# Two attention layers on one core: the scaled query weights of layer 1, by GpSimd from a spread row in place of TensorE products with diagonal matrices

### Which function is being tuned?

```python
def layer0(x):                       # per image
    q, k, v = x @ wq + bq, x @ wk + bk, x @ wv + bv
    attn = softmax(q @ k.T * C ** -0.5)
    return (attn @ v) @ wp + bp + x

def layer1(x):
    h = group_norm(x, gamma, beta)   # per image: x * a + b, with a, b per channel
    q, v, k = split(h @ w_qkv + b_qkv)
    attn = softmax(scale * q @ k.T)
    return (attn @ v) @ w_out + b_out + x
```

### Which lines change?

For each pair the SyncE queue stores `gn_a` (two columns of 128 numbers) to DRAM once the shifts are ready, and reads it back so that all 128 partitions hold both rows. The folded matrix is made transposed to before; GpSimd multiplies it with the spread row into `fold_a`, in SBUF, and ScalarE and VectorE scale and split this as they did the PSUM product. The "Me" uses and `diag` are gone. The multiplication and its readers stand in slots 29, 34, 44 and 49.

```diff
-            put(fold_at, 0, "Me", pair, 0)
+            scaled_at[fold_at], scaled_at[fold_at + TILES - 3] = (pair, 0), (pair, 1)
...
-            put(fold_at + TILES, 0, "Me", pair, 1)
...
-        foldT = sb("foldT", [P, P])
-        diag = [sb(f"diag{i}", [P, P]) for i in range(PAIR)]
+        fold = sb("fold", [P, P])
+        a_rows = nc.dram_tensor("a_rows", [B // PAIR, PAIR, P], F32).ap()
+        a_all = sb("a_all", [P, PAIR, P])
+        fold_a = sb("fold_a", [P, P])
...
+            def spread_factors(pair):      # SyncE
+
+                sp.wait_ge(shift_ready, pair + 1)
+                sp.dma_start(a_rows[pair].rearrange("e p -> p e"), gn_a[:], allow_slow_non_contiguous=True
+                             ).then_inc(a_stored, 16)
+                sp.wait_ge(a_stored, 16 * (pair + 1))
+                if pair:
+                    sp.wait_ge(fold_a_ready, PAIR * pair)
+                sp.dma_start(a_all[:], a_rows[pair].partition_broadcast(P)).then_inc(a_spread, 16)
+
             for b in range(2, B):
                 load_image(b)
+            for pair in range(B // PAIR):
+                spread_factors(pair)
             for i, g in enumerate(outs):
...
+                if n in scaled_at:             # GpSimd
+                    pair, e = scaled_at[n]
+                    k = PAIR * pair + e
+                    pool.wait_ge(*freed(("fold", 1, 0)))
+                    pool.wait_ge(a_spread, 16 * (pair + 1))
+                    if k:
+                        pool.wait_ge(me_ready, k)
+                    nc.gpsimd.tensor_tensor(fold_a[:], fold[:], a_all[:, e, :], ALU.mult).then_inc(fold_a_ready, 1)
                 if n in weights_at:
...
-                            pool.wait_ge(*freed(("Me", pair - 1, e)))
...
-                        nc.gpsimd.tensor_scalar(diag[e][:], ident[:], gn_a[:, e:e + 1], None, ALU.mult
-                                                ).then_inc(w_ready, 1)
...
-                elif kind == "Me":             # ScalarE, at the end of evacuate()
-                    act.wait_ge(shift_ready, s + 1)
-                    nc.scalar.activation(m_hi[1 + c][:], tiles[:, 0, :], ACT.Copy, scale=gn_a[:, c:c + 1]
-                                         ).then_inc(aux_hi, 1)
...
+                if n in scaled_at:             # ScalarE, in the loop of slots behind the aux uses
+                    pair, e = scaled_at[n]
+                    act.wait_ge(fold_a_ready, PAIR * pair + e + 1)
+                    nc.scalar.activation(m_hi[1 + e][:], fold_a[:], ACT.Copy, scale=gn_a[:, e:e + 1]
+                                         ).then_inc(me_hi_ready, 1)
...
-                    nc.vector.scalar_tensor_tensor(m_lo[1 + c][:], tiles[:, 0, :], gn_a[:, c:c + 1],
-                                                   m_hi[1 + c][:].bitcast(F32), ALU.mult, ALU.subtract
-                                                   ).then_inc(freed(use)[0], 1)
...
+                if n in scaled_at:             # VectorE
+                    pair, e = scaled_at[n]
+                    dve.wait_ge(me_hi_ready, PAIR * pair + e + 1)
+                    nc.vector.scalar_tensor_tensor(m_lo[1 + e][:], fold_a[:], gn_a[:, e:e + 1],
+                                                   m_hi[1 + e][:].bitcast(F32), ALU.mult, ALU.subtract
+                                                   ).then_inc(me_ready, 1)
...
-                    last = nc.tensor.matmul(tiles[:, 0, :], wqkT[1][:, 1, :], wqkT[1][:, 0, :], start=True, stop=True)
-                elif kind == "Me":             # TensorE
-                    pe.wait_ge(*freed(("fold", 1, 0)))
-                    pe.wait_ge(w_ready, 2 * (PAIR * s + c) + 1)
-                    last = nc.tensor.matmul(tiles[:, 0, :], foldT[:], diag[c][:], start=True, stop=True)
+                    last = nc.tensor.matmul(tiles[:, 0, :], wqkT[1][:, 0, :], wqkT[1][:, 1, :], start=True, stop=True)
...
                     if l:
-                        pe.wait_ge(*freed(("Me", b // PAIR, b % PAIR)))
+                        pe.wait_ge(me_ready, b + 1)
```

More of the change, by code:

```diff
@@ L114, in two_layers_of_attention @@
     dots_at = {}
+    scaled_at = {}
     V_PARTS = 3
@@ L159, in two_layers_of_attention @@
     outs = [aux_at[k][1] for k in aux_order if aux_at[k][0] == "o"]
-    both = ("q", "v", "wvp", "Me")
+    both = ("q", "v", "wvp")
     hi_number = {use: i for i, use in enumerate(aux_at[k] for k in aux_order
@@ L319, in two_layers_of_attention @@
         w_ready = sem("w_ready")
+        a_stored = sem("a_stored")
+        a_spread = sem("a_spread")
+        fold_a_ready = sem("fold_a_ready")
+        me_hi_ready = sem("me_hi_ready")
+        me_ready = sem("me_ready")
         bias_step = sem("bias_step")
@@ L581, in evacuate @@
                 elif kind == "fold":
-                    nc.scalar.activation(foldT[:], tiles[:, 0, :], ACT.Copy, scale=-1.0).then_inc(freed(use)[0], 1)
-                elif kind == "Me":
-                    act.wait_ge(shift_ready, s + 1)
-                    nc.scalar.activation(m_hi[1 + c][:], tiles[:, 0, :], ACT.Copy, scale=gn_a[:, c:c + 1]
-                                         ).then_inc(aux_hi, 1)
+                    nc.scalar.activation(fold[:], tiles[:, 0, :], ACT.Copy, scale=-1.0).then_inc(freed(use)[0], 1)
                 elif kind == "q":
@@ L910, in make_aux @@
                 elif kind == "v":
-                    pe.wait_ge(w_ready, 2 * (b + 1))
+                    pe.wait_ge(w_ready, b + 1)
                     pe.wait_ge(*freed(("bias2", b // PAIR, 0)))
```

### What did one profiled run look like?

The page is one execution under the profiler, slowest core; times in us unless marked ns, Lnnn a source line. Parts: engine busy times, 40 slices in busy tenths (PEclk is TensorE's granted clock), DMA queues, the critical chain, the costliest instruction groups (busy, mean ns, idle before and its releaser), DMA issues.

```text
span 282.8 us, 4532 instructions
## 1 busy us (share of the span) xinstructions
PE 278.5 (98%) x1585; PEld 237.9 (84%) x1585; DVE 229.4 (81%) x425; ACT 178.1 (63%) x331; POOL 82.8 (29%) x127
## 2 busy tenths in 40 slices
PE   8999999999999999999999999999999999999995
PEld 7888888888888888887888888888888888888894
DVE  1899878798788998988887898869688687869962
ACT  2698666756766765675666847466576657566641
POOL 1888406705365056701102015410100101010000
PEclk9999999999999999999999999999999999999999
DMA  6211231110010100101010010120201121012312
GB/s 169 54 39 26 52 36 41 37 39 0 1 37 3 37 4 9 29 2 37 0 39 0 0 38 3 36 41 12 64 2 37 37 37 41 0 37 40 53 33 65
DMA packets 12613, 8.97 MB, mean 32 GB/s; under 512 B 2672, under 2 KB 11632, under 8 KB 12592
## 3 DMA queue, kind: packets, MB, share of 16 engines
q0 software_dynamic: 1680, 3.96, 6.8%
q1 hardware_dynamic: 10480, 4.66, 6.5%
q10 hardware_dynamic: 432, 0.07, 0.1%
HBM read 6.56 MB, written 2.13 MB: 31 GB/s over the span
## 4 chain that ended last, share of the span: by engine, by line
PE 98%; ACT 0%; issue 0%; DVE 0%
PE scores L967 32%; PE y L1010 30%; PE pT L985 20%; PE aux L930 4%; PE aux L914 3%; PE aux L909 2%; PE aux L846 1%; PE scores L935 1%; PE scores L1010 1%; PE aux L840 1%; PE pT L840 1%; PE aux L896 0%; PE aux L902 0%; PE aux L891 0%; PE aux L875 0%; ACT o_tok L566 0%
## 5 line engine op out<-in xcount | busy, mean ns | idle before, releaser
L792 DVE TENSOR_SCALAR_CACHE_REDUCE nscores<-scores,c_all 128x1024 f32<-128x1024 f32 x64 | 82.0, 1281 | 23.6 <-PE scores L967 22.6
L620 ACT ACTIVATE pT_hi<-pT 128x512 fp32r<-128x512 f32 x128 | 69.3, 595 | 26.2 <-PE pT L985 25.3
L806 DVE TENSOR_TENSOR pT_lo<-pT,pT_hi 128x512 fp32r<-128x512 f32 x128 | 82.0, 682 | 2.9 <-ACT pT_hi L620 2.7
L626 ACT ACTIVATE probs<-nscores,neg_max 128x1024 f32<-128x1024 f32 x64 | 74.0, 1156 | 1.6 <-DVE nscores L792 1.4
L985 PE MATMUL pT<-ident,probs 128*128 128x128 f32 x512 | 66.8, 273 | 0.0
L985 PEld LDWEIGHTS pT<-ident,probs 128*128 128x128 f32 x512 | 59.0, 142 | 5.2 <-issue 0.6
L1010 PE MATMUL y<-pT_hi,v_hi 128*128 128x512 f32 (+1 forms) x128 | 54.6, 427 | 0.0
L967 PE MATMUL scores<-r_hi,q_hi 128*128 128x512 f32 x128 | 51.8, 405 | 0.0
L967 PE MATMUL scores<-r_lo,q_hi 128*128 128x512 f32 x128 | 50.7, 396 | 0.0
L967 PE MATMUL scores<-r_hi,q_lo 128*128 128x512 f32 x128 | 50.3, 394 | 0.0
L1010 PE MATMUL y<-pT_lo,v_hi 128*128 128x512 f32 (+1 forms) x128 | 49.5, 387 | 0.0
(11 more groups left out here) (166 smaller groups left out, 295.6 us busy)
## 6 DMA issues: line engine op xcount, KB each, us to landing
inv_all<-inv_rows POOLq DMA_DIRECT2D x15, 256.0 KB, 4.5
x_in<-in_x_dram SPq DMA_DIRECT2D x8, 256.0 KB, 3.8
out_dram<-o_tok SPq DMA_DIRECT2D x7, 256.0 KB, 2.4
out_dram<-o_tok SPq DMA_DIRECT2D x2, 128.0 KB, 1.8
inv_rows<-inv_sum POOLq DMA_DIRECT2D x15, 2.0 KB, 8.8
w_in<-in_L_conv_w_qkv_dram SPq DMA_DIRECT2D x1, 192.0 KB, 3.3
w_in<-in_L_conv_wq_dram ACTq DMA_DIRECT2D x1, 64.0 KB, 3.0
w_in<-in_L_conv_wk_dram SPq DMA_DIRECT2D x1, 64.0 KB, 3.1
```

The source lines that it names most:

```text
L620: nc.scalar.activation(pT_hi[g % 2][:, PER * half:PER * (half + 1), P * q:P * (q + 1)], pT[half][:], ACT.Copy).then_inc(pT_hi_ready[half], 1)
L626: nc.scalar.activation(probs[n % PBUFS][:], nscores[n % 2][:], ACT.Exp, scale=-1.0, bias=neg_max[:, n:n + 1], accum_out=row_sum[:, n:n + 1 ...
L792: nc.vector.tensor_scalar(nscores[n % 2][:], scores[n % 2][:], c_all[:, n:n + 1], None, ALU.subtract, ALU.min, accum_out=neg_max[:, n:n + ...
L806: nc.vector.tensor_tensor(pT_lo[g % 2][:, rows, cols], pT[half][:], pT_hi[g % 2][:, rows, cols].bitcast(F32), ALU.subtract).then_inc(pT_lo ...
```

### How long did it take before?

| what | before |
|---|---|
| time, median of 3 runs | 284.18 us (284.08 to 284.41) |
| profiled execution: its own time | 284.58 us |
| profiled execution: span | 282.8 us |
| TensorE matmul (PE) busy | 278.5 us, 98% |
| VectorE (DVE) busy | 229.4 us, 81% |
| ScalarE (ACT) busy | 178.1 us, 63% |
| GpSimd (POOL) busy | 82.8 us, 29% |
| the chain that ended last, PE's share | 98% |

### What happened to the run time?

Slower: a run takes 4.3% more time than it did.

| what | before | after |
|---|---|---|
| time, median of 4 runs each | 284.19 us (284.08 to 284.41) | 296.28 us (296.1 to 296.4) |
| ratio, 95% interval | 1 | 1.0428 (1.0413 to 1.0442) |
| span of the profiled execution | 282.8 us | 294.3 us |
| mean granted TensorE clock | 1.000 | 0.982 |
| TensorE busy | 278.5 us, 98% | 278.9 us, 95% |

The kernel became 12.1 us slower. The forecast was 283.3 us, with a range that ended at 285.4 us.

The account below looks back on a forecast made before the run. TensorE, busy for 98% of the span, was taken to bound the kernel. Four removed products save 0.9 us and ScalarE waits no longer than before: 284.18 - 0.9 = 283.3 us, between 282.8 and 285.4.

Parts of the forecast that it names:

- four products with a diagonal matrix: On TensorE, the removed products of the folded matrix cost 0.22 us each, 0.9 us for four, expected to show whole.
- GpSimd's multiplications: On GpSimd, four 128x128 multiplications replace four diagonal builds, at about 0.3 to 0.4 us each.
- the moved reads: On ScalarE and VectorE, which were said to keep their work; no time was added for them.
- the sum of the trip: SyncE queue, factors to multiplication: store and spread take about 6 to 7 us, within some 8.9 us available.
- The way that the prediction named for the other side: Scattered store takes 8.8 us, ScalarE goes on 3.8 us late, twice; about 290.9 us; slower by over 0.2%: chance 0.20.

### Why was the prediction wrong?

**The cause.** The kernel lost 12.1 us because ScalarE and VectorE stand, in program order, for a round trip of the factors through DRAM that takes 20.4 us in the first pair of images and 12.8 us in the second. The program has some 9 us for it before ScalarE goes on later than in the kernel before, and some 11 us before TensorE runs dry (an estimate: the trip less TensorE's idle time is 10.8 us in the first pair, 11.5 us in the second). TensorE ran dry for 9.6 and 1.3 us, and behind the first of the two it worked at half its clock for some microseconds. With the first multiplication of each pair reading a row that lay ready, and all else in place, the kernel took 283.37 us against 284.07 us before. From there to the changed kernel the spans differ by 12.8 us (281.5 to 294.3). The two idle stretches are 10.9 us of it, the low clock about 2. From the small products ahead of the first idle stretch (their first start, 122.95) to the scores behind it (138.28) the changed kernel took 15.3 us, the one without the wait 3.6 us (123.30 to 126.89): 11.7 us, of which 9.6 us are the idle time and some 2.1 us the work done at the low clock.

**What held.** The prediction said that four products with a diagonal matrix cost TensorE 0.22 us each, together 0.9 us, and that this would show whole once nothing waits. The kernel without the wait was 0.70 us faster than before, by its interval 0.5 to 1.05 us. It also put nothing in its sum for GpSimd's multiplications and the moved reads, and with all of them in place that kernel shows no loss. A multiplication took 0.45 to 0.48 us, a little more than the 0.3 to 0.4 us of its estimate.

**What failed: the sum of the trip.** The prediction took a store of 256 numbers for about as fast as a column load of 128 on the same queue, 2.5 us, and a spread of 128 KB for no slower than a load of 256 KB, 3.8 us, together 6 to 7 us. The store took 7.7 us. The likeness of the queue misled it: the trace already had a store to DRAM in single scattered numbers, GpSimd's of the inverse sums, at 8.8 us, and the new one came out near it although SyncE issued it. That it goes to DRAM is not enough to make it slow: stored in pieces of 8 bytes, in SBUF's order, the same 1 KB landed in 2.7 us. Which of the size, the number and the order of the pieces counts, the runs leave open. The Trainium skill ("DMA: Bandwidth & Descriptors", section "Rules for kernel authors") says that a strided last dimension is turned into one descriptor per element; the trace agrees: the packets of under 512 bytes rose by 576 (2672 to 3248) with two stores in single elements, and by 320 (to 2992) with the pieces of 8 bytes, 256 fewer, as two stores with half the pieces would give.

**What failed too: the spread was costed alone.** The prediction took 3.8 us for it and had no term for GpSimd's store of inverse sums, which is issued on another queue shortly ahead of it. The spread landed in 12.8 us where that store was issued 2.9 us ahead of it (13.1 and 13.3 us in two other kernels with the same order), and in about 5 us in both pairs once the store of inverse sums ahead of the first was put behind the multiplication. The same shows with the queues the other way round: GpSimd's 256 KB read of inverse sums, issued 0.3 us behind the scattered store of the factors, landed in 7.5 us (7.8 to 8.1 us in the three other kernels with this store), in 3.5 us in the kernel before and in 3.6 us with the factors stored in pieces of 8 bytes. The Trainium skill ("DMA: Bandwidth & Descriptors", section "Issuing engines are not separate DMA queues") has it that transfers from all issuing engines run on the same 16 DMA engines and interleave. No run here lists which DMA engine took which transfer; what the trace shows is that the spread moved 3 to 7 packets of 1 KB a microsecond from 121 to 129 us and most of the rest from 129 to 131 us, some 8 us later than without that store ahead of it.

**The way that the prediction named for the other side** was a store as slow as GpSimd's, which would hold ScalarE 3.8 us longer per pair and give 290.9 us. The kind of failure was right, and it got a chance of 0.20. Its size was off at both ends. In the second pair the trip was just as it feared, 12.8 us, and ScalarE waited 4.5 us, but TensorE lost only 1.3 us, 3.2 us less, where the prediction counted ScalarE's delay whole. In the first pair ScalarE stood 13.0 us and TensorE 9.6, 3.4 us less, and with GpSimd's store of inverse sums put behind the multiplication the differences were again 3.4 us (5.5 and 2.0) and 3.2 us (4.7 and 1.5). So TensorE's idle time was each time ScalarE's less about 3.3 us. In the first pair the slow spread and the clock, which the prediction had not in its sum, made the loss 11.7 us.

### What carries over to other kernels?

Before a product on the bounding engine is replaced by a trip through DRAM, cost the trip from the slowest transfer of the same form in the trace (here the scattered store, 8.8 us), ask what other transfers are in flight at that time, and compare the trip with the time between the value and its first reader. Where a reader runs in order, place its wait behind all that the bounding engine needs next, or the wait of a side job becomes the bounding engine's: with the first multiplication and its readers one slot later, and the trip as slow as before, TensorE's idle time fell from 10.9 to 6.9 us. Store small columns in the order in which they lie in SBUF and let the reader stride: here that edit took a 7.8 us store to 2.7 us and, together with the other store put behind the multiplication, turned a loss of 12.1 us into a gain of 0.8 us (one run).

### What did the runs show of the hardware?

- Behind an idle stretch of TensorE of 2.0 us its granted clock was 0.50 (1.2 of 2.4 GHz) in one traced run, and the work took 1.7 us longer; behind idle stretches of 1.3 and 1.5 us it was 1.00. So a short wait of TensorE can cost nearly twice its length: here 3.7 us for 2.0 us.
- A 128 KB spread behind a 2 KB store of 4-byte pieces from another queue landed in 12.8 to 13.3 us, and in 4.9 to 5.2 us in the kernel with that store out of its way. The store was late as well: it landed in 12.6 us where 8.4 us was the median of its kind.
- A scattered store's packets say little of when it lands: the 1 KB store of the first pair, issued at 110.49, had all its 272 packets recorded by 112.5 us and landed at 118.1.
